# Offsets of sixteen accumulations read at once at the head of each lap, in a graph network's second pass by source node

## The edit

The load of the offsets moves out of the unit to the head of the lap, and takes sixteen values in place of four. The bounds of the values (`min_val`, `max_val`) stay as they were, and so does the rest of the unit.

```diff
-                def add(n, parity):
-                    _, at = nc.values_load_multi_w_load_instructions(
-                        sum_at[0:1, bass.ds(n * GU, GU)], engines=(mybir.EngineType.Pool,), min_val=0,
-                        max_val=(BUCKETS - 1) * SUM_W)
+                def add(n, parity, at):
                     pool.wait_ge(sum_read.sem, sum_read.at(n + 1))
                     pool.sem_inc(pause.sem, 1)
                     for g in range(GU):
...
                 with pool.Fori(0, LAPS) as i:
+                    _, places = nc.values_load_multi_w_load_instructions(
+                        sum_at[0:1, bass.ds(i * GU * RINGS, GU * RINGS)], engines=(mybir.EngineType.Pool,), min_val=0,
+                        max_val=(BUCKETS - 1) * SUM_W)
                     for v in range(RINGS):
-                        add(RINGS * i + v, v % 2)
+                        add(RINGS * i + v, v % 2, places[GU * v:GU * (v + 1)])
```

## The computation

```python
neigh = node_repr[neighbour_indices]
msg = gelu(_bn(neigh, ...) @ W1 + b1, approximate=False)
sums = segment_sum(msg, node_indices, num_segments=num_nodes)
cnt = segment_sum(ones((E,)), node_indices, num_segments=num_nodes)
agg = sums / maximum(cnt, 1.0)[:, None]
...
```

## Where the time went without the edit

| what | us |
|---|---|
| median of three runs | 12146.07 |
| the profiled execution's time | 12142.64 |
| its span | 12140.9 |
| first addition of the second pass begins, last begins | 2529.30, 3069.35 |
| GpSimd, 2530 to 3045 us: busy, idle by "issue" | 206.1, 217.1 |
| TensorE matmuls, 2530 to 3045 us: busy | 453.8 |

### Profiler output for the unedited kernel

How to read it: one execution, slowest core, us unless ns; L and a number is a source line. 1 busy time by engine, 2 the same in 40 slices (tenths; PEclk the granted TensorE clock), 3 DMA queues, 4 the chain that set the end, 5 groups by cost and what they waited for, 6 DMA issues and landing times. The chain is left out here.

```text
span 12140.9 us, 158951 instructions
## 1 busy us (share of the span) xinstructions
PE 6627.7 (55%) x37108; PEld 5081.8 (42%) x37109; DVE 5137.7 (42%) x14142; ACT 3102.2 (26%) x5721; POOL 8294.3 (68%) x8992
## 2 busy tenths in 40 slices
PE   1366666678599999963333333333333344444443
PEld 1234444468455555553333333333333344443443
DVE  6355555555465665651111112211111255555555
ACT  4122222211454544531111111111111232222223
POOL 3677777744177777756777776777777647777773
PEclk6688888899799999975555556555555556666665
DMA  5733333367344444443333334333333445555553
GB/s 188 166 103 104 105 105 103 105 206 248 90 137 132 132 132 132 133 134 100 104 104 107 105 105 120 100 104 104 106 106 104 119 138 168 168 170 169 171 168 82
DMA packets 1141533, 1571.47 MB, mean 129 GB/s; under 512 B 392123, under 2 KB 871009, under 8 KB 1078576
## 3 DMA queue, kind: packets, MB, share of 16 engines
q1 hardware_dynamic: 870032, 994.46, 25.1%
q0 software_dynamic: 271392, 575.74, 17.6%
HBM read 917.86 MB, written 651.63 MB: 129 GB/s over the span
## 5 line engine op out<-in xcount | busy, mean ns | idle before, releaser
L1456 POOL DMA_INDIRECT E_got<-table,E_idx x3136 | 2958.6, 943 | 1023.7 <-issue 955.0
L1491 PE MATMUL ps<-E_got,E_onehot 128*128 128x128 f32 x6272 | 1460.1, 427 | 2480.2 <-DMA E_got<-table,E_idx 2455.4
L1491 PEld LDWEIGHTS ps<-E_got,E_onehot 128*128 128x128 f32 x6272 | 1355.8, 328 | 2584.6 <-issue 2584.6
L2007 POOL DMA_INDIRECT m_got<-table,idx x1568 | 1484.3, 947 | 710.2 <-issue 471.8
L2253 POOL DMA_INDIRECT a_got<-table,a_idx x1568 | 1479.6, 944 | 588.7 <-issue 477.6
L1723 POOL DMA_INDIRECT by_source<-to_send,pos_i x1568 | 1527.8, 974 | 489.7 <-issue 452.4
L1467 DVE COPY E_idx<-src_T 128x8 int32 (+1 forms) x392 | 92.2, 235 | 3182.1 <-PE ps L1491 3181.3
L1513 ACT ACTIVATE E_sums<-ps 128x512 f32<-128x512 f32 x784 | 468.0, 597 | 3482.7 <-PE ps L1491 3482.7
L2372 PE MATMUL ps<-a_msg,a_onehot 128*128 128x136 f32 x3136 | 609.4, 369 | 47.7 <-ACT a_sums L2399 47.7
L2372 PEld LDWEIGHTS ps<-a_msg,a_onehot 128*128 128x128 f32 x3136 | 563.6, 268 | 75.9 <-ACT a_sums L2399 75.9
L1659 PE MATMUL ps<-of_bucket,up_to 128*128 128x400 bf16 x392 | 160.6, 410 | 768.3 <-DVE of_bucket L1611 683.1
(11 more groups left out here) (442 smaller groups left out, 13334.4 us busy)
## 6 DMA issues: line engine op xcount, KB each, us to landing
runs<-E_sums SPq DMA_DIRECT2D x196, 1024.0 KB
g_rows<-by_source SPq DMA_DIRECT2D x124, 1056.0 KB
runs<-a_sums SPq DMA_DIRECT2D x98, 1088.0 KB
ranks_in<-ranks_d SPq DMA_DIRECT2D x99, 1024.0 KB
rows_in<-by_run SPq DMA_DIRECT2D x1568, 64.0 KB
runs<-m_sums SPq DMA_DIRECT2D x98, 1024.0 KB
E_got<-table,E_idx POOLq DMA_INDIRECT x3136
ea<-edge_attr SPq DMA_DIRECT2D x97, 512.0 KB
```

The lines of the kernel that those rows point to most:

```text
L1456: nc.gpsimd.indirect_dma_start(got[:, v, t, :], None, tab_in, bass.IndirectOffsetOnAxis(ap=idx4[:, v, t:t + 1], axis=0)).then_inc(gathered ...
L1491: ins = nc.tensor.matmul(bank(2 * (v % 2) + t // 4)[:, (t % 4) * F:(t % 4 + 1) * F], onehot[:, v, t, :], got[:, v, t, :], start=True, stop ...
L2007: nc.gpsimd.indirect_dma_start(got[:, v, t, :], None, tab_in, bass.IndirectOffsetOnAxis(ap=idx4[:, v, t:t + 1], axis=0)).then_inc(gathered ...
```

## On the chip

Change in run time: -0.19%.

The kernel takes 12121.97 us (median of 15 runs, 12117.87 to 12126.29) against 12146.07 us of 15 runs before: ratio 0.9981, 95% interval [0.9973, 0.9989], a gain of some 24 us, clear of the noise though small. The profiled execution took 12125.64 us, span 12123.9 us.

A forecast was written before the change was run, and what follows sets the result against it. The prediction took GpSimd's queue to bound the second pass; 2 us over 31 laps and some 3 us in the first lap made a likely gain of 2 to 5 us from 12146 us: 12144 us, range 12122 to 12164 us.

The forecast's parts named there:

- GpSimd sets the pace of the second pass, so its queue's register work is on the path.: Second pass: ScalarE waits 425.8 us of 515 us for GpSimd's additions, so GpSimd's queue time between additions counts.
- No offset is taken away; each keeps its fetch and its check.: Load of offsets: each value keeps a register operation of about 0.147 us, an assertion of 0.018 us, and its fetch.
- Sixteen values cost 5.22 us on GpSimd's queue, or 5.82 us as on TensorE's, against 4 x 1.32 = 5.28 us, so a lap gains 0.06 us or loses 0.54 us.: Load at the lap's head: over 31 laps, 2 us gained at GpSimd's extrapolated price or 17 us lost at TensorE's.
- the forecast's way to a loss: Sixteen values at TensorE's queue price, with bunched additions winning nothing in the first lap: 12146 + 17 = 12163 us.
- Some 3 us are won once, in the first lap.: First lap: its load falls into the wait for the first unit, so up to three 1.32 us loads leave the path.
- The longer stop starves nobody.: Head of the lap: two copied units and two PSUM halves between TensorE and GpSimd cover the stop; GpSimd stays slower.

## Looking back

### Why the prediction was right in its mechanism and wrong in one size

The main cause of the measured gain of 24 us: each load of offsets costs GpSimd's queue a fixed part of about 0.2 us besides about 0.29 us a value, and the change pays that part once a lap of four units instead of four times. A lap of the pass fell from 17.50 to 16.85 us, 19.5 us over thirty laps, and the first lap gave 2.2 us more. With all sixteen offsets loaded at the head of the lap, but by four loads of four, the lap was 17.48 us and the launch did not move (12156.14 against 12158.3 us beside it); with two loads of eight the lap was 17.09 us and the launch 13.5 us faster. So it is the number of loads that counts, not where they stand. Of the fixed 0.2 us, about 0.07 lie in the fetch itself (0.32, 0.565 and 1.054 us for 4, 8 and 16 values); the rest was not split further.

The measured 12121.97 us stands on the low edge of the forecast range of 12122 to 12164 us. No term of the forecast's sum led there: its likely gain was 2 to 5 us. That the range reached about that far is luck.

- *GpSimd sets the pace of the second pass, so its queue's register work is on the path.* Right. Before, ScalarE waited 425.8 of 515 us for GpSimd's additions, and after the change still 370.4 us. With the bounds checks of the sixteen values left out the stop at the head fell by 3.71 us and the lap by 2.56 us, to 14.29 us, where TensorE works without a pause and sets it; the launch was 98.7 us faster than the kernel before.
- *No offset is taken away; each keeps its fetch and its check.* Right, and the reason why a quarter of the loads gives so little: sixteen checks at 0.232 us are 3.7 us of the 4.81 us that the new load costs.
- *Sixteen values cost 5.22 us on GpSimd's queue, or 5.82 us as on TensorE's, against 4 x 1.32 = 5.28 us, so a lap gains 0.06 us or loses 0.54 us.* This is the step that failed. The load of sixteen costs 4.81 us and the four old ones 4 x 1.36 = 5.44 us: a lap gains 0.63 us in the pauses. Of the 0.57 us between that and the forecast's 0.06, the price of sixteen makes 0.41 and the four old loads, each 1.36 instead of 1.32 us (the difference of the pauses of 1.77 and 0.41 us), make 0.16. The 5.22 us took its step of 1.30 us for four more values from four values on GpSimd's queue to eight on the SP queue, as if both ran at one pace. So it counted the SP queue's slower checks as price per value, and with 1.32 us for the first four values and 1.30 for each further four it left almost nothing for a fixed part. Eight values on GpSimd's own queue cost 2.52 us, not 2.62, and the step is 2.52 - 1.36 = 1.16 us. The checks are about 0.233 us apart on GpSimd's queue, (1011.0 - 1009.2) / 7 = 0.257 us on SP's and (10014.8 - 10010.5) / 15 = 0.287 us on TensorE's. That the sixteen would cost 5.82 us as on TensorE's queue, the forecast's way to a loss, fails for the same reason: the slower checks make 16 x 0.054 = 0.86 of the 1.01 us between 5.82 and 4.81.
- *Some 3 us are won once, in the first lap.* Right in its place, a little large: from the first to the last addition of the first lap it took 14.95 us before and 12.73 us after, 2.2 us less. Three loads left that lap, and TensorE's pace took a part back as three waits for copies of 1.03 to 1.08 us. With all sixteen offsets loaded at the head by four loads of four, the first lap took the same 12.73 us.
- *The longer stop starves nobody.* Right: after the first addition GpSimd waited for a copy three times, 3.2 us in all, and only in the first lap.

So thirty laps x 0.65 us and 2.2 us once make 21.7 us of the pass. The median moved by 24.1 us, with an interval of about 13 to 33 us; the remaining 2.4 us are not traced to anything. The two traced executions lie only 17.0 us apart (spans of 12140.9 and 12123.9 us), since the one after the change took 3.0 us more ahead of the pass and 1.7 us more behind it; the gain is therefore read from the pass itself. The forecast of 12144 us, a gain of 2 us, was short by the 0.6 us a lap.

### What to carry to other kernels

Price a load of values into registers as a fixed part plus a part per value, and take both from loads on the same engine's queue: the same form ran at another pace on another queue here, and two sizes from two queues gave a wrong slope. When few values are loaded often on the engine that sets the pace, fewer and larger loads win the fixed parts alone; look first at what each value costs, here its bounds check, and leave it out where the values are known to be in bounds by the way they are made.

### What the hardware showed that was not expected

The queues of the engines did the same check at different speeds: about 0.233 us apart on GpSimd's, 0.257 on SP's, 0.287 on TensorE's, though the records of the single instructions are alike (146 or 147 ns and 18 ns). Each queue's figure comes from another place in the kernel; why they differ was not tested.

The fetch alone took 0.32 us for four values, 0.565 for eight and 1.054 for sixteen on GpSimd's queue, about 0.06 us a value. The fetch of four values in the kernel before:

```profile
L1810 POOLq TENSOR_LOAD <-sum_at x1: 320/320/320, 2781.6 to 2781.6; - x1
```

The Trainium skill, "DMA: Bandwidth & Descriptors", section "Latency and other measured facts", gives about 600 ns as the floor of a `tensor_load`; these fetches from SBUF do not agree: the one of four values took about half of it, and the one of eight stands a little under it.

TensorE's granted clock after the change, in a table by stretches (busy us of PE, PEld, DVE, ACT, POOL, then the clock, the DMA share, GB/s), and TensorE's timeline in the last of them:

```profile
2800.00:2850.00 50.00, 43.05 (x382) 42.56 (x381) 27.43 (x12) 7.25 (x12) 20.96 (x48) 1.00 0.77 258
2850.00:2900.00 50.00, 44.57 (x367) 44.08 (x366) 27.50 (x12) 6.65 (x11) 20.88 (x48) 0.93 0.75 245
...
2857.94 16.06 PE L1834 MATMUL ps<-g_rows,g_onehot 128*128 128x130 f32 x128 [2.31 <-ACT g_part L1797]
2874.83 14.53 PE L1834 MATMUL ps<-g_rows,g_onehot 128*128 128x130 f32 x128 [0.83 <-ACT g_part L1797]
```

TensorE now has its pauses in one piece, 2.31 us a lap, and in some stretches the mean granted clock falls to 0.93, between its levels of 2.4 and 1.2 GHz; a burst of 128 matmuls then took 16.06 instead of 14.53 us. With four loads of four at the head (pauses of up to 3.0 us) the stretches from 2600 to 3000 us stood at 0.95 to 0.97. Before the change (pauses for ScalarE of at most 0.9 us) and with two loads of eight (0.9 to 1.4 us) the stretches from 2600 to 2950 us stood at 1.00. Other stretches with pauses of 2.3 us stood at 1.00 too, so the pauses alone do not say when the clock falls. It cost nothing here, as the slow burst only shortened TensorE's next wait, to 0.83 us.
